# A graph network's third edge stage: how far VectorE and ScalarE run ahead, where sums are copied, where gathers are issued

## The diff under test

For the stage `Fp` alone the step of VectorE's and ScalarE's programs is labelled two tiles ahead and no longer four. The order of statistics, activation and split among themselves stays; the copies of a finished group's sums move. Before, they came at the end of the step that splits the group's second next tile; now they stand in the step of the next tile, behind the split's first half and the activation of the tile after on ScalarE, and ahead of statistics and of the split's second half on VectorE. GpSimd's gathers `4n+8` to `4n+11` stood ahead of the scatters of group `n`; now `4n+6` to `4n+9` do (8 and 9 for the first group), so that two of four follow. The first steps of the node pass `Z` on VectorE and ScalarE come all behind the last step of `Fp`. `Bp` and `Dp` keep `lead=4` and their order.

```diff
--- before.py
+++ after.py
@@ -96,9 +96,10 @@
 
 
 
-    def __init__(self, number, tile0, evac0, norm0, tiles, ln0=None, unit0=None):
+    def __init__(self, number, tile0, evac0, norm0, tiles, ln0=None, unit0=None, lead=4):
         self.number, self.tile0, self.evac0, self.tiles = number, tile0, evac0, tiles
         self.norm0, self.ln0, self.unit0 = norm0, ln0, unit0
+        self.lead = lead
 
     def set_graph(self, same, index):
         self.same, self.index = same, index
@@ -145,7 +146,7 @@
     Bp = EdgePass(0, NT, 0, NT, ET, ln0=NT, unit0=NT // GT)
     C = NodePass(1, NT + ET, NT)
     Dp = EdgePass(1, 2 * NT + ET, ET, NT + ET, ET)
-    Fp = EdgePass(2, 2 * NT + 2 * ET, 0, NT + 2 * ET, EC, ln0=NT + ET, unit0=NT // GT + ET)
+    Fp = EdgePass(2, 2 * NT + 2 * ET, 0, NT + 2 * ET, EC, ln0=NT + ET, unit0=NT // GT + ET, lead=2)
     Z = NodePass(2, Fp.tile0, 2 * NT, norm0=Fp.norm0 + EC, ln0=Fp.ln0 + EC, unit0=Fp.unit0 + EC,
                  unroll=2 * U, ahead=6)
 
@@ -773,9 +774,9 @@
                 gather(Fp, g, acc2, WIDE)
             pool.wait_ge(tables_zeroed, 16 * NT // GT)
             for n in range(GROUPS):
-                for q in range(GROUP):
-                    if GROUP * n + q + LEAD < EC:
-                        gather(Fp, GROUP * n + q + LEAD, acc2, WIDE)
+                for g in range(GROUP * n + LEAD - (PAIR if n > 0 else 0), GROUP * n + LEAD + PAIR):
+                    if g < EC:
+                        gather(Fp, g, acc2, WIDE)
                 pool.wait_ge(sums_s, 2 * (n + 1))
                 pool.wait_ge(sums_v, 3 * (n + 1))
                 pool.wait_ge(added, 16 * (2 * ET + GROUP * n))
@@ -949,7 +950,8 @@
                 if ep is not Fp and inside(h, ep.tiles):
                     split_high(ep, h, k + 1)
                 held = hold if not isinstance(i, int) else sc.wait_ge
-                b = i * U + k + 2
+                lead = ep.lead
+                b = i * U + k + lead - 2
                 if inside(b, ep.tiles):
 
                     c = k % 2
@@ -962,11 +964,11 @@
                     else:
                         held(summed, b - 1)
                     held(normed, ep.norm0 + b + 1)
-                    weight = rows[:, (k + 2) % GS, D:D + 1] if ep is Fp else rec[:, 2, bass.ds(b, 1)]
+                    weight = rows[:, (k + lead - 2) % GS, D:D + 1] if ep is Fp else rec[:, 2, bass.ds(b, 1)]
                     sc.activation(parted[:, c, 0, :], act[:, c, :], ACT.Copy, scale=weight).then_inc(rows_hi, 1)
-                n = i * U + k + 3
+                n = i * U + k + lead - 1
                 if inside(n, ep.tiles):
-                    c = (k + 3) % U
+                    c = (k + lead - 1) % U
                     s = c % GS
                     if isinstance(n, int) and n < 2 and ep is Bp:
                         sc.wait_ge(turned, ep.tile0 + n - 1)
@@ -977,20 +979,20 @@
                         sc.activation(act[:, c % 2, :], rows[:, s, 0:D], ACT.Relu,
                                       scale=rstd[:, c:c + 1], bias=nmean[:, c:c + 1]).then_inc(normed, 1)
                     else:
-                        sc.wait_ge(gathered[s], 16 * (ep.number * (ET // GS) + i * (U // GS) + (k + 3) // GS + 1))
+                        sc.wait_ge(gathered[s], 16 * (ep.number * (ET // GS) + i * (U // GS) + (k + lead - 1) // GS + 1))
                         sc.activation(act[:, c % 2, :], rows[:, s, 0:D], ACT.Relu).then_inc(normed, 1)
-                a = i * U + k + 4
-                if ep.ln0 is not None and inside(a, ep.tiles):
-                    std_unit(ep, a, (k + 4) % U, 1)
-                if ep is Fp and k % GROUP == GROUP - 1 and inside(t0 := i * U + k, ep.tiles):
-
-                    n = i * PER_ROUND + k // GROUP
+                if ep is Fp and k % GROUP == 0 and inside(t0 := i * U + k - 1, ep.tiles):
+
+                    n = i * PER_ROUND + (k - 1) // GROUP
                     held(summed, t0 + 1)
                     if not isinstance(n, int) or n >= 2:
                         held(added, 16 * (2 * ET + GROUP * (n - 1)))
                     for q in (0, 2):
-                        sc.activation(sum_msgs[k // GROUP % 2][:, q, 0:D], psZ[:, q, :], ACT.Copy, scale=QUARTER)\
+                        sc.activation(sum_msgs[(k - 1) // GROUP % 2][:, q, 0:D], psZ[:, q, :], ACT.Copy, scale=QUARTER)\
                           .then_inc(sums_s, 1)
+                a = i * U + k + lead
+                if ep.ln0 is not None and inside(a, ep.tiles):
+                    std_unit(ep, a, (k + lead) % U, 1)
                 if ep is Bp and isinstance(i, int) and i == 0 and 0 <= k < KC:
 
                     split_high_of_matrix(2, slice(k, k + 1), A.tile0 + NT)
@@ -1009,7 +1011,7 @@
             sc.wait_ge(added, 16 * ET)
             steps(sc, NT, U, 1, step_c, after_last=ahead_of(step_d, 4))
             steps(sc, ET, U, 0, step_d, tail=1)
-            steps(sc, EC, U, 4, step_f, tail=1, after_last=ahead_of(step_z, Z.ahead, Z.ahead - 4))
+            steps(sc, EC, U, 2, step_f, tail=1, after_last=ahead_of(step_z, Z.ahead, Z.ahead - 1))
             steps(sc, NT, Z.unroll, 0, step_z, tail=2)
 
 
@@ -1360,47 +1362,17 @@
 
             def edge_step(ep, i, k):
                 layernorm = ep.ln0 is not None
-                a = i * U + k + 4
-                n = i * U + k + 3
+                lead = ep.lead
+                a = i * U + k + lead
+                n = i * U + k + lead - 1
                 if layernorm and inside(n, ep.tiles):
-                    scale_of(ep, n, (k + 3) % U, 1)
-                if layernorm and inside(a, ep.tiles):
-                    v.wait_ge(gathered[(k + 4) % GS],
-                              16 * (ep.number * (ET // GS) + i * (U // GS) + (k + 4) // GS + 1))
-                    v.bn_stats(stats[:, (k + 4) % U, :], rows[:, (k + 4) % GS, 0:D]).then_inc(stat, 1)
-                if layernorm and inside(n, ep.tiles):
-                    shift_of(ep, n, (k + 3) % U, 1)
-                h = i * U + k + 1
-                if ep is not Fp and inside(h, ep.tiles):
-                    split_lower(ep, h, k + 1)
-                if layernorm and inside(a, ep.tiles):
-                    tile_moments(ep, a, (k + 4) % U)
-                halving = ep is Fp and k % GROUP == GROUP - 1 and inside(a, ep.tiles)
-                if halving:
-                    n = i * PER_ROUND + (k + 4) // GROUP
-                    w = (k + 4) // GROUP % 2
-                    degrees = rows[:, GROUP * w:GROUP * (w + 1), D]
-                    wait(v, grouped, n - 1)
-                    v.tensor_copy(degree_halves[:, w, :, 0], degrees).then_inc(halved, 1)
-                b = i * U + k + 2
-                if inside(b, ep.tiles):
-
-                    c = k % 2
-                    weight = rows[:, (k + 2) % GS, D:D + 1] if ep is Fp else rec[:, 2, bass.ds(b, 1)]
-                    v.wait_ge(rows_hi, ep.number * ET + b + 1)
-                    v.scalar_tensor_tensor(out=parted[:, c, 1, :], in0=act[:, c, :], scalar=weight,
-                                           in1=parted[:, c, 0, :], op0=ALU.mult, op1=ALU.subtract)\
-                     .then_inc(rows_lo, 1)
-                if halving:
-                    v.wait_ge(halved, 2 * n + 1)
-                    if not isinstance(n, int):
-                        v.sem_inc(dve_turn, 1)
-                    v.tensor_tensor(degree_halves[:, w, :, 1], degrees, degree_halves[:, w, :, 0], ALU.subtract)\
-                     .then_inc(halved, 1)
-                if ep is Fp and k % GROUP == GROUP - 1 and inside(t0 := i * U + k, ep.tiles):
-
-                    n = i * PER_ROUND + k // GROUP
-                    w = k // GROUP % 2
+                    scale_of(ep, n, (k + lead - 1) % U, 1)
+                if ep is Fp and inside(n, ep.tiles):
+                    shift_of(ep, n, (k + lead - 1) % U, 1)
+                if ep is Fp and k % GROUP == 0 and inside(t0 := i * U + k - 1, ep.tiles):
+
+                    n = i * PER_ROUND + (k - 1) // GROUP
+                    w = (k - 1) // GROUP % 2
                     v.wait_ge(summed, t0 + 1)
                     if not isinstance(n, int) or n >= 2:
                         v.sem_inc(dve_turn, 1)
@@ -1413,6 +1385,39 @@
                         v.sem_inc(dve_turn, 1)
                     v.tensor_reduce(sum_msgs[w][:, :, D], psS[:, w, 0:2 * GROUP].rearrange("p (t h) -> p t h", h=2),
                                     AX_X, ALU.add).then_inc(sums_v, 1)
+                if layernorm and inside(a, ep.tiles):
+                    v.wait_ge(gathered[(k + lead) % GS],
+                              16 * (ep.number * (ET // GS) + i * (U // GS) + (k + lead) // GS + 1))
+                    v.bn_stats(stats[:, (k + lead) % U, :], rows[:, (k + lead) % GS, 0:D]).then_inc(stat, 1)
+                if layernorm and ep is not Fp and inside(n, ep.tiles):
+                    shift_of(ep, n, (k + lead - 1) % U, 1)
+                h = i * U + k + 1
```

(28 more changed lines are left out.)

## What the kernel has to compute

```python
def layernorm(x): return (x - mean(x)) / sqrt(var(x) + 1e-5)          # over the 512 features

def rel_graph_conv(h, src, dst, etypes, norm, basis, comp, bias, loop_w, apply_relu):
    hb = einsum('nd,bdo->bno', h, basis)                              # 4 bases
    coef = comp[etypes]
    m = sum(coef[:, b, None] * hb[b][src] for b in range(4)) * norm[:, None]
    out = segment_sum(m, dst, num_segments=n) + bias + h @ loop_w
    return relu(out) if apply_relu else out

h = relu(layernorm(x))                                                # x: 10000 x 512
h = rel_graph_conv(h, ..., basis0, comp0, bias0, loop0, True)         # first layer
x = x + rel_graph_conv(h, ..., basis1, comp1, bias1, loop1, False)    # second layer

h = relu(layernorm(x))                                                # third layer: GCN
row, col = concat(src, arange(n)), concat(dst, arange(n))             # 5000 edges + self loops
dis = rsqrt(segment_sum(ones, row))
out = segment_sum((dis[row] * dis[col])[:, None] * (h @ W.T + b)[row], col)
return x + relu(out)
```

## The kernel as it stood

| | |
|---|---|
| time, median of 3 runs | 1389.09 us (1387.96 to 1394.23) |
| profiled execution | 1389.81 us, span 1388.0 us |
| busy, whole span | PE 1207.5, DVE 972.7, ACT 832.8, POOL 908.5 us |
| third layer's edge stage | first gather 980.54 us, first matmul 989.35 us, first scatter 1002.07 us, last scatter's issue 1121.96 us |
| POOL in the stage's steady part, 1030 to 1060 us | busy 24.52 us of 30 |

### One profiled run, no edit

How to read it: one execution, slowest core, us unless ns; L and a number is a source line. 1 busy time by engine, 2 the same in 40 slices (tenths; PEclk the granted TensorE clock), 3 DMA queues, 4 the chain that set the end, 5 groups by cost and what they waited for, 6 DMA issues and landing times.

```text
span 1388.0 us, 26024 instructions
## 1 busy us (share of the span) xinstructions
PE 1207.5 (87%) x6396; PEld 629.9 (45%) x6397; DVE 972.7 (70%) x2099; ACT 832.8 (60%) x1401; POOL 908.5 (65%) x725
## 2 busy tenths in 40 slices
PE   5999999979999849999999999997456639999997
PEld 4655555535444415555545444443122215555553
DVE  8798888876877515878876566663566627777774
ACT  3577787747666512444443455553456528888885
POOL 0076777746667553777777566664588748888886
PEclk9999999999999979999999999999576669999999
DMA  8777677677888765787878577776599966888872
GB/s 278 253 234 231 227 243 230 227 258 132 167 162 181 125 126 181 235 260 234 253 241 259 144 134 126 122 127 85 115 197 202 188 169 192 263 263 257 255 250 89
DMA packets 120986, 274.80 MB, mean 198 GB/s; under 512 B 12944, under 2 KB 12944, under 8 KB 120926
## 3 DMA queue, kind: packets, MB, share of 16 engines
q1 hardware_dynamic: 90462, 202.50, 45.7%
q0 software_dynamic: 30464, 71.58, 29.2%
HBM read 152.37 MB, written 121.66 MB: 197 GB/s over the span
## 4 chain that ended last, share of the span: by engine, by line
PE 37%; DMA 22%; issue 15%; POOL 9%; DVE 8%; ACT 6%; SPq 1%; DVEq 1%; POOLq 0%; ACTq 0%
PE psZ L1480 29%; DMA acc<-edge_ring,index 14%; PE psT L1518 4%; DMA acc<-oring 4%; POOL acc L646 4%; POOL acc L783 3%; DMA xring<-acc,edge_ring 2%; DVE edge_ring L1265 2%; ACT edge_ring L946 1%; DVE flag L1143 1%; PE psS L1468 1%; SPq L463 1%; DVE oring L1339 1%; ACT actT L838 1%; POOL combined L671 1%
## 5 line engine op out<-in xcount | busy, mean ns | idle before, releaser
L1480 PE MATMUL psZ<-node_w,actT 128*128 128x512 f16 x2880 | 663.6, 380 | 10.8 <-DVE actT L1295 5.9
L1480 PEld LDWEIGHTS psZ<-node_w,actT 128*128 128x128 f16 x2880 | 280.4, 98 | 305.9 <-DVE actT L1295 12.1
L838 ACT ACTIVATE actT<-psT 128x512 f16<-128x512 f32 x336 | 199.5, 594 | 256.0 <-PE psT L1518 233.6
L1298 DVE TENSOR_TENSOR actT<-psT,actT 128x512 f16<-128x512 f32 x256 | 176.6, 690 | 208.7 <-ACT actT L838 207.6
L1480 PE MATMUL psZ<-rel_w,actT 128*128 x1152 | 267.3, 382 | 13.8 <-issue 6.9
L646 POOL DMA_INDIRECT acc<-edge_ring,index x96 | 158.0, 1646 | 147.6 <-ACT edge_ring L946 98.7
L1480 PEld LDWEIGHTS psZ<-rel_w,actT 128*128 128x128 f16 x1152 | 111.5, 98 | 133.3 <-issue 24.9
L946 ACT ACTIVATE edge_ring<-psZ 128x512 f32<-128x512 f32 x96 | 57.3, 597 | 141.4 <-DMA acc<-edge_ring,index 65.0
L1592 PE MATMUL psZ<-combined,basis 128*128 128x512 f16 x160 | 61.5, 560 | 57.1 <-DVE combined L1391 41.1
L1295 DVE SCALAR_TENSOR_TENSOR actT<-psT,actT 128x512 f16<-128x512 f32 x80 | 54.9, 686 | 66.7 <-ACT actT L838 65.9
L747 POOL TENSOR_TENSOR gring<-gring,bias 128x1024 f32<-128x1024 f32 x40 | 95.3, 2383 | 3.9 <-issue 3.7
(11 more groups left out here) (181 smaller groups left out, 2094.7 us busy)
## 6 DMA issues: line engine op xcount, KB each, us to landing
rel_w<-acc SPq DMA_DIRECT2D x60, 516.0 KB, 4.1
acc<-zeros SPq DMA_DIRECT2D x41, 516.0 KB, 4.8
acc<-oring SPq DMA_DIRECT2D x40, 516.0 KB, 5.4
acc<-oring SPq DMA_DIRECT2D x40, 512.0 KB, 2.8
xring<-acc SPq DMA_DIRECT2D x40, 512.0 KB
xring<-in_x SPq DMA_DIRECT2D x40, 448.0 KB
gring<-in_x SPq DMA_DIRECT2D x40, 448.0 KB
gring<-acc SPq DMA_DIRECT2D x20, 516.0 KB, 5.2
```

The lines of the kernel that those rows point to most:

```text
L838: sc.activation(actT[:, k % 2, 0, :], psT[:, k % 2, :], ACT.Relu if pp is C else ACT.Copy)\
L1298: ins = v.tensor_tensor(actT[:, s, 1, :], psT[:, s, :], actT[:, s, 0, :], ALU.subtract)
L1480: last = pe.matmul(psZ[:, k % ZS, :], actT[:, s, part, c * P:(c + 1) * P], weights(half, c), start=(c == 0 and part == 0 and half == 0), s ...
```

## Expected

GpSimd's issuing was taken to bound the edge stage, where the change acts. 1389.1 us, less 1.4 us won at the stage's start, plus 0.7 us lost near its end, gave 1388.4 us, range 1385 to 1393.

## Measured

New time over old: 0.9979, so close to no change.

| | before | changed |
|---|---|---|
| time, median of 22 runs each, in turn on one chip | 1390.24 us (1386.55 to 1394.23) | 1387.37 us (1383.28 to 1392.69) |
| ratio to before | | 0.9979 (95% interval 0.9970 to 0.9989) |
| span of the profiled execution | 1388.0 us | 1385.9 us |
| edge stage: first gather, first scatter | 980.54, 1002.07 us | 980.51, 998.89 us |
| first scatter of the last group | 1116.39 us | 1114.26 us |

The change gains 0.2%, 2.9 us. Up to the stage the two traces agree to 0.03 us (first gather). The first scatter comes 3.18 us sooner, the first scatter of the last group only 2.13 us sooner, and the span is 2.1 us shorter. So the profile's whole difference lies in this stage: a gain of 3.2 us at its start, of which 1.05 us is given back on the way.

The account below looks back on a forecast made before the run.

Parts of the forecast that it names:

- copied first, the sums are ready 1.4 us sooner: Start of the edge stage: the first group's sums, copied first, are ready about 1.4 us sooner; all scatters behind move up.
- GpSimd's issuing sets the pace and the change alters neither number: Edge stage: GpSimd's issuing fills 30.2 of 30 us; a group takes 12.70 us, its gathers 5.12 us, both unchanged.
- late gathers are read 12.3 us behind a group's first scatter, and what follows fits, barely, into two groups: Edge stage: late gather read at 12.3 us; with what follows 22 to 25.5 us, where two groups allow 25.4.
- The loss near the end: Near the edge stage's end: an allowance of 0.7 us lost, because the late gathers' way only barely fits.

## Afterwards

### Why the direction and the range were right, and two terms of the sum too small

The prediction was 1388.4 us, 0.7 us below before: 1.4 us won at the stage's start, 0.7 us lost near its end. Measured were 1387.37 us and a ratio of 0.9979 (0.9970 to 0.9989), 2.9 us; a second set of runs gave 0.9991 (0.9978 to 1.0005), about 1.2 us, an interval that holds no change as well. Within 0.5%, as forecast. That the time came out so near has some luck in it: the sum started from 1389.1 us, a median of three, and 22 runs of the same kernel gave 1390.24. The range, 1385 to 1393 us, would have held no change too.

- **Main cause: the first group's sums reach GpSimd sooner, and the rest of the stage moves up with them, less what it gives back.** GpSimd's issuing is full from the first scatter up to the last two groups, before and after: 24.52 and 24.07 us busy in the 30 us from 1030 to 1060 us, and with 0.30 us ahead of each issue all 30. So nothing else in the stage gets much shorter. The first scatter moved from 1002.07 to 998.89 us, 3.2 us, 1.05 us was given back up to the last group, and the span fell by 2.1 us. In two traces each the first scatter came 21.5 and 20.2 us behind the first gather before, 18.4 and 18.1 us with the change, and 18.2 and 19.3 us with all four gathers of a group put back ahead of its scatters. The time from TensorE's end of the group to whole sums was 1.2 us in all four of the latter, 2.7 and 3.1 us before, and 3.0 us with the sum copies alone put back: the copies and the shift make the advance, not the gathers. This is shown for the traces' stage; that the advance alone makes the kernel faster isn't, as with the gathers put back it took 0.9995 (0.9979 to 1.0010) and 0.9997 (0.9982 to 1.0011) of before. There the stage behind the first scatter was 1.3 to 2.0 us longer than before, 116.3 and 115.6 us against 114.3, and GpSimd's issues took 1.4 to 1.7 us longer in all.
- **The step "copied first, the sums are ready 1.4 us sooner" named the right thing and was too small for the sum.** The copies gave 1.5 us: from TensorE's end of the group to whole sums it took 2.67 us before and 1.17 us after (3.11 and 1.17 us in a second pair of traces). Left out was the shift, a VectorE instruction of 0.14 us whose result ScalarE's activation waits for, and which now stands ahead of the next tile's statistics. The diff shows it, and I read the order as unchanged. The run of matmuls of the second to fourth tile began 10.66 us behind the first gather before and 9.91 us after (10.38 and 9.95 in the second pair). In the five other traces it began at 9.98 to 10.02 us in the four with the shift ahead and at 10.47 us with the shift alone put back, so about 0.5 us of this is the shift's. The rest of the 3.2 us, 0.9 us, was a shorter run of 18 matmuls, 7.18 and 6.28 us, at a mean granted clock of 0.57 and 0.65 of full speed; that isn't the change's: in the second pair the clock was 0.74 and 0.68, the runs took 5.71 and 5.99 us, and the advance was 2.1 us. Two executions of one kernel differ as much (6.06 us at 0.67 and 7.07 us at 0.57, with the gathers put back).
- **The step "GpSimd's issuing sets the pace and the change alters neither number" held within 0.1 us a group.** A group took 12.78 us in the changed kernel's steady part and 12.70 us before. With two of each four scatters left out a group took 11.4 us, so the pace was GpSimd's.
- **The step "late gathers are read 12.3 us behind a group's first scatter, and what follows fits, barely, into two groups" held.** Late gathers are the two of each four that are issued behind a group's scatters. One was read at 12.40 us. The way from a group's first scatter to that of two groups later, which the prediction put at 22 to 25.5 us, took 25.4 to 25.9 us where GpSimd waited for its sums: the top of that range and 0.4 us beyond. So in three groups of the middle GpSimd stood 0.1 to 0.5 us (up to 0.7 us in a second trace), which the sum had left out.
- **The loss near the end was 1.0 us and not 0.7 us.** The last two groups took 25.6 us against 24.6 us, 25.2 against 24.6 in the second pair. There GpSimd has few or no gathers left to issue, the landing of the scatters sets the pace at 12.3 us a group, and the sums, which need the two last gathers, come later than that: 2.88 us of wait at 1101.39 us, ended by the sums.
- **Not seen: how much of the order is needed once two gathers come late.** With the sum copies alone put back behind the statistics the kernel took 1.032 of before (1.029 to 1.035), 44 us more: VectorE waited 9.3 us a group for a late gather with finished sums uncopied behind it. With the shift alone put back it took 1.0135 (1.0105 to 1.0164): ScalarE's copies stood behind an activation that waited for it.
- **Also not seen: GpSimd's issues depend on when VectorE splits.** With the gathers put back in the old order more of GpSimd's issues begin inside VectorE's split and take longer, 3.2 us in the stage against 1.3 to 1.4 us with the late gathers. That is about what the late gathers cost: on one chip the stage took 115.67 us behind the first scatter with them and 115.60 us without. The timed runs, 1387.96 us with the late gathers and 1389.07 us without, have intervals that overlap. Whether the late gathers gain anything stays open.

### What to carry to other kernels

Where one engine's issuing fills a stage, reordering the others is worth no more than its effect on the moment when that engine can begin, plus what its own instructions become shorter; add these from the first work of that engine on, not from busy shares. In a program that runs in order look at each wait for a slow transfer and ask what finished work stands behind it: in this kernel moving transfers later was harmless only with the copies, and the small inputs of what precedes the copies, moved ahead of that wait (without the one it took 1.032 of before, without the other 1.0135).

### What the hardware showed that I had not expected

A GpSimd indirect-DMA issue that begins inside VectorE's split, an operation of 0.75 us with two inputs in SBUF (`act` and `parted`), is held until about 0.6 us after the split's start. Over the nine traces 90 of 700 issues in this stage began inside a split. The 33 that began 0.11 to 0.49 us into it all took longer, and offset and lengthening together made 0.57 to 0.66 us: 0.50 us longer at an offset of 0.11, 0.39 at 0.20, 0.30 at 0.33, 0.13 at 0.48 us. The twelve at 0.50 to 0.59 us took 0.02 to 0.15 us longer, and those at 0.6 us or later their usual time within 0.04 us. Of the 30 in the first 0.1 us, 10 took 0.52 to 0.55 us longer and 20 their usual time. None of the 610 others was longer by over 0.08 us, though 251 of them had a split begin while they ran. The changed kernel's first scatter is one of the 10: 2.15 us for a usual 1.62, at 998.89 us, with a split begun at 998.82 us. So an issue that begins first goes undisturbed, and one that begins 0.11 us or more behind a split's start waits; in the first 0.1 us it goes either way.

The Trainium skill, "SBUF — State Buffer", section "SBUF: two separate sides", states that VectorE and GpSimd share one pair of SBUF ports under an exclusive lock, also for VectorE operations with two SBUF inputs against GpSimd operations that read SBUF, and that the one that starts first has it while the other is fully blocked. The traces agree where the split begins first: GpSimd waits. The wait ended about 0.6 us into an operation recorded with 0.75 us, so here the lock wasn't held to the recorded end. The other half doesn't show in the records: 270 splits began while an issue ran, and each was recorded with 0.72 to 0.75 us, the usual time. That the ports are the cause is the page's; no run here left them out. The Trainium skill's "Perfetto Trace Analysis", section "Per-instruction lifecycle: what the profiler-reported window actually captures", advises taking GpSimd's times from start to start and not from the reported durations; here both say the same, 1037.35 - 1035.69 = 1.66 us for the lengthened gather against 1038.60 - 1037.35 = 1.25 us for the next.
